# Flow sums of a graph layer: two matmuls of 512 and 256 columns in place of three of 256, and two additions per sum

### What does this kernel compute?

```python
x = x + relu(layer_norm(segment_sum(dinv[src] * dinv[dst] * h[src], dst) + b))   # h = layernorm(x) @ W.T
x = x + moe0(layernorm(x))      # 8 experts, top 2, width 256
x = x + gat(layernorm(x))       # second graph layer, 4 heads
x = x + moe1(layernorm(x))      # 8 experts, top 1, hidden width 1024
```

### What was edited?

The PSUM tile of a sum becomes 512 columns wide. The high and the middle part of a row go through one matmul of 512 columns, high into the first half, middle into the second; the low part goes through a second matmul into the first half. VectorE adds the first half to the accumulator, waits for that addition, and adds the second half.

```diff
-        sum_ps = [ps(f"sum_ps{k}", D) for k in range(2)]
+        sum_ps = [ps(f"sum_ps{k}", 2 * D) for k in range(2)]
...
+        half_added = sem("half_added")
...
-                v.tensor_tensor(into, sum_ps[i % 2][:, :], into, ALU.add).then_inc(added, 1)
+                v.tensor_tensor(into, sum_ps[i % 2][:, 0:D], into, ALU.add).then_inc(half_added, 1)
+                dve.wait_ge(half_added, step + 1)
+                v.tensor_tensor(into, sum_ps[i % 2][:, D:2 * D], into, ALU.add).then_inc(added, 1)
...
-                    for part in range(3):
-                        ins = t.matmul(sum_ps[i % 2][:, :], onehot[i // AHEAD % 2][:, i % AHEAD * T + u, :],
-                                       rows[i % RING][:, u, part * D:(part + 1) * D],
-                                       start=(u == 0 and part == 0), stop=(u == T - 1 and part == 2))
+                    picks = onehot[i // AHEAD % 2][:, i % AHEAD * T + u, :]
+                    t.matmul(sum_ps[i % 2][:, :], picks, rows[i % RING][:, u, 0:2 * D], start=(u == 0), stop=False)
+                    ins = t.matmul(sum_ps[i % 2][:, 0:D], picks, rows[i % RING][:, u, 2 * D:3 * D], start=False, stop=(u == T - 1))
```

### What did one profiled run look like?

One profiled execution on the slowest core, in us unless ns is written; L12 is line 12 of the kernel. 1 busy time (PEld: TensorE's weight loads), 2 busy tenths in 40 slices (PEclk: granted clock), 3 DMA queues, 4 the chain that ended last, 5 costly groups with the idle time before them and its releaser, 6 DMA issues. The chain is left out here.

```text
span 5134.4 us, 76708 instructions
## 1 busy us (share of the span) xinstructions
PE 3737.6 (73%) x19857; PEld 2817.3 (55%) x19857; DVE 3388.8 (66%) x9204; ACT 2415.8 (47%) x7580; POOL 3477.1 (68%) x3623
## 2 busy tenths in 40 slices
PE   6277777777777777776677767777677676768998
PEld 4155656666566556665455555555555454545665
DVE  6655555555555555554788888888878888874454
ACT  5323333333333333333566666676666766661222
POOL 4377777777777777774777777777777777733222
PEclk9589999999999999998776777777767777778999
DMA  4655555555555555553455555555555555534221
GB/s 132 201 162 170 170 170 169 170 170 170 170 170 166 170 170 170 170 169 96 140 149 149 152 150 150 149 151 144 159 144 153 149 150 152 149 104 144 75 78 48
DMA packets 338619, 766.70 MB, mean 149 GB/s; under 512 B 79926, under 2 KB 178328, under 8 KB 338046
## 3 DMA queue, kind: packets, MB, share of 16 engines
q0 software_dynamic: 202512, 593.49, 41.3%
q1 hardware_dynamic: 135662, 168.07, 9.9%
HBM read 712.42 MB, written 58.60 MB: 150 GB/s over the span
## 5 line engine op out<-in xcount | busy, mean ns | idle before, releaser
L826 POOL DMA_INDIRECT flow_rows<-table,edges x1708 | 1629.0, 954 | 609.5 <-issue 500.6
L1438 POOL DMA_INDIRECT gat_steps_rows<-table,edges x1708 | 1632.0, 955 | 556.9 <-issue 488.8
L1875 PE MATMUL gat_steps_sum_ps<-gat_steps_rows,gat_steps_onehot 128*128 128x264 f32 x3416 | 1123.1, 484 | 271.2 <-DVE acc L1593 258.0
L1173 PE MATMUL flow_sum_ps<-flow_rows,flow_onehot 128*128 128x256 bf16 x5124 | 764.6, 290 | 438.9 <-DMA flow_rows<-table,edges 355.0
L1875 PEld LDWEIGHTS gat_steps_sum_ps<-gat_steps_rows,gat_steps_onehot 128*128 128x128 f32 x3416 | 765.5, 236 | 482.6 <-DVE acc L1593 302.0
L1173 PEld LDWEIGHTS flow_sum_ps<-flow_rows,flow_onehot 128*128 128x128 bf16 x5124 | 495.4, 104 | 639.4 <-issue 307.0
L1741 ACT ACTIVATE gat_steps_rows<-gat_steps_rows 128x64 f32<-128x64 f32 x3408 | 825.1, 335 | 0.0
L899 DVE TENSOR_TENSOR acc<-flow_sum_ps,acc 128x256 f32 x854 | 360.3, 422 | 665.8 <-PE flow_sum_ps L1173 644.8
L1593 DVE TENSOR_TENSOR acc<-gat_steps_sum_ps,acc 128x264 f32 x854 | 369.4, 433 | 251.8 <-PE gat_steps_sum_ps L1875 174.8
L1225 PE MATMUL flow_y_ps<-flow_w,flow_hid 128*128 128x256 f32 x1568 | 431.8, 400 | 85.4 <-DVE flow_x_blk L985 44.7
L1215 PE MATMUL flow_hid_ps<-flow_xn_t,flow_w 128*128 128x128 f32 x3136 | 456.7, 293 | 12.0 <-ACT flow_hid L1108 11.8
(11 more groups left out here) (382 smaller groups left out, 5395.4 us busy)
## 6 DMA issues: line engine op xcount, KB each, us to landing
gat_steps_drow<-drow SPq DMA_DIRECT2D x107, 512.0 KB
flow_rows<-table,edges POOLq DMA_INDIRECT x1708, 3.1
gat_steps_rows<-table,edges POOLq DMA_INDIRECT x1708
expert_w<-in_L_ffn_w SPq DMA_DIRECT2D x16, 1024.0 KB, 7.1
table<-start_parts SPq DMA_DIRECT2D x49, 192.0 KB, 1.8
gat_steps_mask<-masks SPq DMA_DIRECT2D x428, 12.1 KB
table<-flow_row SPq DMA_DIRECT2D x49, 130.0 KB, 2.9
gat_steps_self_row<-table SPq DMA_DIRECT2D x49, 130.0 KB
```

Of the source, the lines that this page charges most:

```text
L826: nc.gpsimd.indirect_dma_start(out=rows[n % RING][:, t, :], out_offset=None, in_=g["table0"][:, :], in_offset=bass.IndirectOffsetOnAxis(ap ...
L1173: ins = t.matmul(sum_ps[i % 2][:, :], onehot[i // AHEAD % 2][:, i % AHEAD * T + u, :], rows[i % RING][:, u, part * D:(part + 1) * D], star ...
L1438: nc.gpsimd.indirect_dma_start(out=rows[w % RING][:, t, 0:RW], out_offset=None, in_=g["table1"][:, :], in_offset=bass.IndirectOffsetOnAxis ...
L1875: ins = t.matmul(sum_ps[(w * SPW + s) % BANKS][:, :], onehot[k][:, i, :], rows[r][:, i, :], start=(i == s * T), stop=(i == s * T + T - 1))
```

### What were the times without the change?

| | before |
|---|---|
| median of 3 runs | 5133.72 us |
| profiled execution | 5136.15 us, span 5134.4 us, mean granted clock 0.839 |
| flow fetches, first to last start | 193.2 to 2341.7 us |
| flow stage, 1300 to 1600 us: PE, DVE, ACT, POOL busy | 225.30, 171.61, 103.53, 227.31 us |
| the same stretch: granted clock, DMA share | 0.95, 0.60 |
| DVE L899, the additions of the flow sums | 854, 360.3 us busy |

### What was predicted before the run?

The prediction took GpSimd's issue of fetches to bound the flow phase, with TensorE waiting for rows. Matmuls and VectorE's addition cost nothing on the path; only the tail showed: 5133.7 + 2 = 5136 us, range 5128 to 5170.

### Faster or slower?

Run time went up by 2.0%.

The change made the kernel slower: 5238.35 us (median of 8 runs, 5227.21 to 5248.3) against 5135.35 us for the kernel before on the same chip, a ratio of 1.0201 (95% interval 1.0189 to 1.0214).

What follows compares the result with a forecast made beforehand.

Steps and rivals of the forecast that it cites:

- The fetches bound the phase before: Flow phase: GpSimd issues fetches back to back, 1.25 us a fetch and 2.5 us a step, whatever the other engines do.
- The wide matmuls give and take nothing: TensorE: the same 1536 columns in four matmuls instead of six, nothing to 0.1 us a step, nothing on the path.
- VectorE goes to 0.8 busy, so the fetches keep their pace: Flow phase: VectorE rises from 0.5 to 0.6 busy to about 0.8, and the fetches go on at their pace.
- The argument from the second graph phase: There VectorE runs at 0.8 to 0.9 busy and fetches still follow by issue alone, so the flow phase should too.
- The rival: TensorE-VectorE hand-over: 0.41 us of the addition against 0.30 slack, 0.11 us a step, about 5230 us; slower in all 0.26.
- Slower had a chance of 0.26: Whole kernel: chance given to a slower result, against 0.68 for within 0.2% and 0.06 for faster.
- The addition's cost was read as 0.62 us: VectorE: the second, dependent addition adds about 0.62 us a step, 530 us over 854 steps.
- The tail would grow by 0 to 3 us: After the last fetch: the last sums, up to some five, come 0.62 us later each, 0 to 3 us.

### Why was the prediction wrong?

The main cause of the 2.0% is the second, dependent addition that VectorE makes for every sum. It adds 0.45 us to each step of the relay in which TensorE fills one of two PSUM tiles, VectorE empties it, and both exchange the results of the experts in program order. That relay had a slack of about 0.30 us a step over the fetches (TensorE waited 180.9 us for rows over 595 steps). What goes beyond the slack keeps the ring of 14 buffers full, and the fetches wait. With the old matmuls and the second addition alone the kernel took 5215.09 us against 5128.35; with the new matmuls and one addition it took 5127.59.

- **The fetches bound the phase before: right.** GpSimd issued them by its own pace of 1.25 us, and with the matmuls alone changed it still did.
- **The wide matmuls give and take nothing: right.** Six matmuls of 256 columns and two of 512 with two of 256 stream the same 1536 columns; that edit alone measured 0.9999 (0.9989 to 1.0008).
- **VectorE goes to 0.8 busy, so the fetches keep their pace: this is the step that failed.** VectorE's busy share did not even reach 0.8: from 1300 to 1600 us it went from 171.61 to 214.66 us of 300, that is 0.57 to 0.72. But the share doesn't decide, since each engine also stands for the other. The argument from the second graph phase, which runs at 0.8 to 0.9 and keeps pace, compared shares of another programme with other waits. The number that did decide was in the prediction as its rival: 0.30 us of slack. The rival put 0.41 us of the addition on the relay, 0.11 beyond the slack, and came to about 5230 us. Measured were 93.0 us more in the phase, 0.109 us a step, and 5238 us. Its mechanism was right; that its number came so close was partly luck, as it took two thirds, a share that no row gives, of a cost read too large. Slower had a chance of 0.26, because a share was given more weight than a wait.
- **The addition's cost was read as 0.62 us, and it is 0.45.** The 0.62 came from two additions of successive steps; the halves of one sum start 0.45 us apart. The error made the cost look larger and so did not lead to the wrong forecast; nearly all of the 0.45 fell on the relay (0.30 of slack used up and 0.11 beyond it). The same 0.62 us, taken as busy time, made the forecast share of 0.8: the second addition is busy for 0.42.
- **The tail would grow by 0 to 3 us: wrong, 23.3 us.** That was counted for a relay that keeps up. A relay that doesn't keep up has the ring of 14 buffers full when the last fetch is issued, and GpSimd waited 40.2 us for the last block in place of 16.8.

That it is a threshold and not a price by the microsecond, three runs show. With a second addition of 64 columns, 0.28 us a step, the kernel took 5130.67 us against 5128.35. With the second addition made independent of the first, 0.33 us a step, it took 5138.5 against 5127.33. Without the loads of accumulator addresses, which hold VectorE's sequencer 1.62 us in seven steps or 0.23 us a step, it took 5139.45 us against 5127.33 with both dependent additions in place. In all three no fetch waited over 0.3 us for sums and the second graph phase started no more than 1 us later than before (2447.2, 2449.6 and 2452.7 us for its first weight load, against 2451.8 in the profile before, from another chip); the 11 and 12 us of the last two were not located. So the threshold lies between 0.33 and 0.45 us a step, a little above the 0.30 that the wait for rows gave. Beyond it nearly everything counts: from 0.33 to 0.45 is 0.12 us a step, some 100 us over 854 steps, and the second phase moved by 95.2 (2544.8 - 2449.6). And that TensorE's time is in the relay too, one run shows: without the low parts' matmul, VectorE unchanged, the kernel took 5172.14 us against 5128.35, and the ratio fell from 1.0201 to 1.0091.

The granted clock fell from 0.91-0.96 to 0.85-0.88 in the stage, as TensorE stood up to 5.6 us in one piece for VectorE. It is a consequence of the second addition: the new matmuls alone kept 0.95, and the old matmuls with the second addition had 0.87. It feeds back, since a wide matmul of a sum takes 0.63 us at the lower level (1.2 GHz) and 0.38 at the full one (2.4 GHz). How much of the 93 us comes that way was not separated. It may be much: from 700 to 2200 us TensorE's busy time, as the profile models it, was 2.02 us a step (1140.86 us over 564) and with the new matmuls alone, at 0.95, it was 1.88 (1120.82 us over 597), a difference as large as the 0.11 us that the relay runs over. The Trainium skill's page "TensorE: Matmul & The Clock Gate", section "What's actually happening", says that the gate sets the clock by how busy TensorE has been of late, with two levels; the trace agrees, as in one hold TensorE stood 4.30 us and the granted clock, 1.00 from 1295 to 1302 us, was 0.55 from 1302 to 1306, behind the stand.

### What carries over to other kernels?

When an off-path engine gets more work, don't ask how busy it will be. Take the wait that the coupled engines have for the resource that sets the pace, divide it by the steps, and compare it with the full start-to-start cost of the new work. In this kernel the wait said 0.30 us a step; work of 0.28 and 0.33 us was free for the phase, of work of 0.45 us nearly everything beyond the threshold came through, and the full ring made the tail 23.3 us longer. Splitting one accumulation into two halves that have to be added one after the other puts work on the engine that frees the buffers and, as the matmuls stream the same columns, takes none from the other. Making the second addition independent, or freeing VectorE of its loads, gave back nearly all of the loss, in kernels that left part or all of the sums out; a way to do either and keep the sums was not run.

### What did the runs show of the hardware?

- Two dependent additions of 128x256 f32 on VectorE, a semaphore between them, start 0.45 us apart; independent ones, into two different tiles, start 0.34 us apart. In this kernel those 0.11 us a step lay beyond the slack and were worth most of the 2%. The Trainium skill's page "VectorE: DVE Perf Modes", section "The DRAIN you can't avoid", reports eight copies that took as long with a semaphore after each as with one at the end, and concludes that the semaphore costs nothing extra there. Here a wait for it cost 0.11 us; the measurement decides for this shape.
- At full clock the matmul behind a wide one (512 columns) starts 0.22 us later and the one behind 256 columns 0.11 us later, by columns and not by instructions, so four matmuls took TensorE as long as six (5127.59 us against 5128.35 with that edit alone).
- One load of seven addresses held VectorE's sequencer for 1.62 us (median of 108 in the trace after), and no row of the busy time shows it: it lies in an idle gap ahead of the one-hots. With the loads left out that idle time fell from 189.4 to 29.3 us over the run.
